# Moving one silu of the first chunk from the common activation stretch into a stretch of its own

### Which function is being tuned?

```python
xn = layernorm(x)                                  # the input of both branches
# recurrent branch, on layernorm(xn) * gamma + beta
u, z = split(xn2 @ in_proj_w)                      # two halves of 2048
u = silu(causal_conv4(u) + conv_b)
Bm = (u @ x_proj_w)[..., 16:]
delta = softplus(u @ dt_proj_w + dt_proj_b)
A = -exp(A_log)
h[t] = h[t-1] * exp(delta[t] * A) + u[t] * delta[t] * Bm[t]   # 16 states
y = sum_over_states(h) + u * D_param
s = (y * silu(z)) @ out_proj_w + xn
# other branch
g = silu(tanh(xn @ weight @ aux1 @ aux2 + bias))
out = x + s * g
```

### Which lines change?

Two entries of the placement tables. In the first chunk the silu of this chunk's own z is issued behind the decay of state 6 of the tile before its use (22) and no longer behind that of state 3 (19), where the silus of the conv and of the coming chunk's z stay. In tile 14 of that chunk the copies of z out of PSUM are issued behind states 7 and 8 and no longer behind 6 and 7. The silu of tile 15's z itself, which tile 14's table places behind state 1, stays. The work done is the same, on the same data.

```diff
 MORE = [
-    {"vs": (19,), "es": (19,), "zs": (19,), "uo": (13, 15)},
+    {"vs": (19,), "es": (22,), "zs": (19,), "uo": (13, 15)},
     {"rl": (6, 8), "dd": (8, 9), "u": (11, 12)},
     {"vs": (19,), "es": (19,), "zs": (19,)},
     {"g": (17,), "dd": (7, 10), "d": (4, 4)}]
 MNEXT = [
-    {"d": (6, 6), "rl": (7, 8), "ex": (8, 9), "ln": (9, 10),
+    {"eo": (7, 8), "d": (6, 6), "rl": (7, 8), "ex": (8, 9), "ln": (9, 10),
      "dd": (10, 11)},
     {"rl": (6, 9), "g": (17,)},
     {"dd": (9, 11)}]
```

### What did one profiled run look like?

The page is one execution under the profiler, slowest core; times in us unless marked ns, Lnnn a source line. Parts: engine busy times, 40 slices in busy tenths (PEclk is TensorE's granted clock), DMA queues, the critical chain, the costliest instruction groups (busy, mean ns, idle before and its releaser), DMA issues.

```text
span 3008.7 us, 37589 instructions; the slowest of 8 cores (2985.8 to 3008.7 us)
## 1 busy us (share of the span) xinstructions
PE 2342.6 (78%) x10048; PEld 963.0 (32%) x10048; DVE 2641.0 (88%) x1584; ACT 2064.0 (69%) x2690; POOL 2454.5 (82%) x844
## 2 busy tenths in 40 slices
PE   5976888878776777777868788788768778778789
PEld 3432333333232233222323333333323333333334
DVE  5756999999979999999889999999798998898961
ACT  5756777777767777777667777777666666666641
POOL 5767998898869888888878888888688988888842
PEclk9988999999998888888889999999879999999899
DMA  8885222233233222222132223212252232232234
GB/s 228 220 225 163 65 58 64 70 85 71 57 78 116 71 70 70 64 69 61 60 137 67 70 70 99 70 57 67 84 179 74 92 102 74 91 102 81 77 104 134
DMA packets 158371, 285.55 MB, mean 95 GB/s; under 512 B 76559, under 2 KB 78991, under 8 KB 156824
## 3 DMA queue, kind: packets, MB, share of 16 engines
q1 hardware_dynamic: 154712, 260.08, 27.5%
q0 software_dynamic: 3456, 23.07, 5.2%
HBM read 235.00 MB, written 92.15 MB: 109 GB/s over the span
## 4 chain that ended last, share of the span: by engine, by line
PE 32%; DVE 29%; issue 18%; ACT 13%; POOL 5%; DMA 3%; DVEq 1%; SPq 1%; ACTq 0%; POOLq 0%
DVE hb L855 23%; PE psf L1196 9%; PE psf L1265 7%; ACT psf L1074 6%; PE psf L1310 5%; POOL pbf L1504 4%; PE psf L1251 3%; PE psf L1298 3%; DVE dl L820 2%; PE psf L1215 2%; ACT uc L981 1%; DVE yb L833 1%; ACT L1074 1%; ACT zr L962 1%; DMA lnx<-x_tm 1%
## 5 line engine op out<-in xcount | busy, mean ns | idle before, releaser
L1504 POOL TENSOR_TENSOR pbf<-wu,brep 128x2048 bf16<-128x2048 bf16 x512 | 2076.8, 4065 | 318.1 <-DVE hb L855 298.6
L855 DVE TENSOR_TENSOR_SCAN hb<-psf,hst,pbf 128x1024 bf16<-128x1024 f32 x768 | 1749.9, 2331 | 113.6 <-ACT psf L1074 103.5
L1074 ACT ACTIVATE psf<-dl,aneg 128x1024 f32<-128x1024 f32 x1024 | 1134.4, 1113 | 453.3 <-DVE hb L855 436.7
L1265 PE MATMUL psf<-hb,idb 128*128 128x512 bf16 x2048 | 595.7, 422 | 401.7 <-DVE hb L855 401.0
L855 DVE TENSOR_TENSOR_SCAN hb<-psf,pbf 128x1024 bf16<-128x1024 f32 x256 | 568.6, 2271 | 62.5 <-ACT psf L1074 40.1
L1251 PE MATMUL psf<-uc,wdt 128*128 128x512 bf16 x2032 | 513.1, 416 | 134.3 <-ACT uc L981 128.7
L1265 PEld LDWEIGHTS psf<-hb,idb 128*128 128x128 bf16 x2048 | 188.1, 105 | 765.4 <-issue 657.4
L1196 PE MATMUL psf<-xh,win 128*128 128x512 bf16 x1536 | 392.8, 402 | 11.0 <-ACT uc L981 9.8
L1251 PEld LDWEIGHTS psf<-uc,wdt 128*128 128x128 bf16 x2032 | 211.2, 106 | 431.1 <-issue 240.7
L1215 PE MATMUL psf<-upre,cdg 128*128 128x512 bf16 x1024 | 234.9, 382 | 0.1
L1196 PEld LDWEIGHTS psf<-xh,win 128*128 128x128 bf16 x1536 | 157.4, 103 | 221.5 <-issue 66.9
(11 more groups left out here) (100 smaller groups left out, 1753.2 us busy)
## 6 DMA issues: line engine op xcount, KB each, us to landing
wdt<-wdt_sp SPq DMA_DIRECT2D x64, 512.0 KB, 3.7
win<-win_sp SPq DMA_DIRECT2D x48, 512.0 KB, 3.5
lnx<-x_tm SPq DMA_DIRECT2D x44, 512.0 KB, 4.2
brep<-b_sp SPq DMA_DIRECT2D x32, 512.0 KB, 6.3
out_tm<-lnx SPq DMA_DIRECT2D x32, 512.0 KB, 2.8
yb_sp<-yb SPq DMA_DIRECT2D x63, 256.0 KB, 3.5
cdg<-cd_sp SPq DMA_DIRECT2D x48, 256.0 KB, 3.0
sz_sp<-zr SPq DMA_DIRECT2D x48, 256.0 KB, 2.7
```

The source lines that it names most:

```text
L855: h.tensor_tensor_scan(hb[:, m % 8, :], decays(m), pbf[:, m // 2 % 3, s % 2, :], 0.0 if c == 0 else hst[:, j, s:s + 1], ALU.mult, ALU.add) ...
L1074: h.activation(decays(m), dl[:, q % 2, :], AF.Exp, scale=aneg[:, q % NJ, s:s + 1]).then_inc(a_da, 1)
L1265: x = h.matmul(yps[:, p * HT:(p + 1) * HT], idb[:], hb[:, m % 8, p * HT:(p + 1) * HT], start=(s == 0), stop=False)
L1504: h.tensor_tensor(pbf[:, m // 2 % 3], wu[:, q % 2, None, :].broadcast_to([128, 2, TS]), brep[:, 2 * k:2 * k + 2, :], ALU.mult).then_inc(g_ ...
```

### How long did it take before?

| | before |
|---|---|
| median of 3 runs (lowest, highest) | 3011.45 us (3010.27, 3084.87) |
| profiled execution: time, span of its slowest core | 3010.46 us, 3008.7 us |
| spans of the 8 cores | 2985.8 to 3008.7 us |
| granted TensorE clock, mean by core | 0.907 to 0.911 |
| busy: DVE, POOL, PE, ACT | 88%, 82%, 78%, 69% |
| busy from 600 to 700 us (first chunk): DVE, POOL, PE, ACT | 93.69, 90.79, 78.94, 78.95 us |
| ScalarE table loads at the silu of this chunk's z (`L955`) | 16, 1283 ns each |

### Faster or slower?

About level: a run takes 0.39% more time than it did.

| | before | after |
|---|---|---|
| median of 20 runs each, beside each other | 3012.23 us | 3024.75 us |
| ratio of times, with its 95% interval | | 1.0039 [1.0023, 1.0055] |
| spans of the 8 cores | 2985.8 to 3008.7 us | 2995.9 to 3017.7 us |
| granted TensorE clock, mean by core | 0.907 to 0.911 | 0.904 to 0.907 |
| the 13 tiles from the gate of tile 0 to that of tile 13, sum, mean of 8 cores | 517.1 us | 520.5 us |

The kernel became 0.4% slower; 0.39% of 3012 us are 11.7 us. In some executions the cores of a die show a lower granted clock and the time is some per cent longer; the medians are over all 20 executions, the ratio leaves those out, and tiles are read only from cores of a die without it. The last three rows come from the starts of the 16 gates (`yb<-psf,szr`, one for each tile) in VectorE's timeline of every core.

A forecast was written before the change was run, and what follows sets the result against it. The prediction took VectorE's scans to set the pace in the first chunk, the other chunks unchanged. Its terms, -13 + 14 + 3, made some 3 us slower: 3014 us, range 3001 to 3026.

The forecast's parts named there:

- the 13 ordinary tiles: First chunk, tiles of about 39.6 us: 13 us given back in 14 tiles, 12 to 16 us lost over 15 stretches.
- the two sides: First chunk: -13 us from the silu removed behind state 3 against +12 to +16 us from that added behind state 6.
- the common stretch: ScalarE behind the decay of state 3: removing one silu there gives VectorE 0.96 us back in 14 tiles, -13 us.
- The new stretch: ScalarE behind state 6's decay: load, silu, load back, about 3.6 us; 0.8 to 1.0 us shows, plus 0.1 to 0.2.
- The sum itself: First chunk, 15 added stretches behind the decay of state 6: +12 to +16 us in all.
- the size of tile 14: Tile 14, first chunk: silu lands behind ScalarE's wait for TensorE, ahead of the copy freeing delta's bank; about +3 us, once.
- a lead of 2.8 us: First chunk, state 7: its decay ended 2.8 us before its scan needed it, covering that much of about 3.6 us.

### Why was the prediction right in its range and wrong in its terms?

**The main cause.** The kernel became 11.7 us slower mostly because of tile 14 of the first chunk, which lost 7.8 us (52.8 to 60.6 us): the two halves of its delta product, which ran in one block, each came to wait for a copy of z, 3.43 and 2.51 us. With the change made in that tile alone, on the kernel before, the tile took 60.9 us, the 13 tiles ahead of it what they took before, and the kernel was 5.7 us over before (2 to 9); with that tile alone put back, the kernel was 1.2 us over before (-2 to 5). In the changed kernel the 13 ordinary tiles lost 3.5 us together.

**Right: that the two sides nearly cancel in an ordinary tile.** The silu taken out of the common stretch (a table load, the silus, a load back, behind state 3) was to give back 0.96 us; the gap ahead of the scan of state 4 fell from 1.86 to 0.92 us, which is 0.94. The new stretch was to leave 0.8 to 1.0 us as a gap ahead of the scan of state 7, and 0.1 to 0.2 us behind it by softplus steps without a lead; 0.76 us and about 0.2 us were measured, 1.04 us together from start to start. The ordinary tile went from 39.6 to 39.7 us.

The Trainium skill, page "ScalarE: Activation LUTs", section "What ACT_TABLE_LOAD costs", gives about 1283 ns for a table load and about 1380 ns for a drain with it, 2.66 us for each switch. This case's trace agrees with the load (1.28 us) and shows no time for a drain, and the trace decides here: the load at 662.24 starts 0.02 us after the decay ahead of it, and the silu starts 0.01 us after the load.

**Held by the width of the range: the time.** The forecast was 3 us slower, and the loss was 11.7 us. The measured 3024.75 us lie 1.25 us under the upper end of the range of 3001 to 3026 us, which reached from 10 us faster to 15 us slower; that the time fell inside, and on the slower side, is in part luck. The sum itself was also made a little too small: 0.9 to 1.2 us for each of 15 new stretches are 13.5 to 18 us, not 12 to 16, so that by its own terms the loss was 3.5 to 8 us.

**Wrong: the size of tile 14.** The prediction counted 16 tiles of about 39.6 us each, but tile 14 took 52.8 us already before, and tile 15 44.9; already then the scan of state 8 stood 6.08 us for the state sum, which TensorE makes behind the delta product. The tile lost 7.8 us where about 3 were forecast. The prediction held that ScalarE waits there for TensorE anyway, that the new stretch lands behind that wait, ahead of the copy that frees the bank for the delta product, and that this costs about 3 us. That much is there, and TensorE waits 3.43 us for the first copy. What was overlooked is the second copy, which the change moves from behind state 7 to behind state 8. At state 7 ScalarE's order has a softplus step that reads the first half of the delta product. So the second copy stands behind a step that waits for the first half, the second half needs the bank that this copy empties, and the halves, which ran as one block of 7.07 us, come one after the other, with a wait of 2.51 us between them. With the two copies moved alone, and every silu in its old place, tile 14 took 57.2 us instead of 52.8; in the changed kernel with the second copy alone put back it took 57.6 instead of 60.6. The place of the second copy is thus worth 3.0 us of tile 14's loss, measured in the changed kernel, and the rest, 4.8 us, goes with the stretch and the first copy behind it, which no run took apart, as the first copy waits for the silu in that stretch. This part too is more than the 3 us that were forecast. The second copy did not have to move as far as state 8: put behind state 7, right behind the first copy, it stands ahead of the softplus step.

The Trainium skill, page "TensorE: Matmul & The Clock Gate", section "Architectural detail: the array is 16× 32×32, not 1× 128×128", calls ScalarE's queue strictly first in, first out. The trace agrees: ScalarE stood idle for 5.21 us ahead of the softplus step at 839.78, while the copy at 841.40 had its input since TensorE's product of z, which began at 829.40 and took 1.89 us.

Behind the waits TensorE's clock was lower too. With the two copies moved alone, the 16 matmuls behind the wait of 2.51 us took 5.30 us on each of the eight cores, and on the slowest core the 16 ahead of it 3.62 us. The windows of its two halves, the column before the last two being the granted clock (`PEclk`):

```profile
core 7: us, PE busy (x) PEld busy (x) DVE busy (x) ACT busy (x) POOL busy (x), PEclk, DMA share, GB/s
828.62:832.24 3.62, 3.62 (x17) 1.47 (x15) 1.60 (x1) 0.00 (x0) 1.87 (x1) 1.00 0.00 0
834.75:840.05 5.30, 5.30 (x17) 2.09 (x18) 0.00 (x0) 0.46 (x1) 0.00 (x0) 0.68 0.01 3
```

After the change the first half took 4.91 us behind its wait of 3.43 us, on the slowest core, and the second 3.61 us. The windows of the two halves, and of the one block before:

```profile
834.70:839.60 4.90, 4.88 (x16) 1.79 (x16) 1.82 (x1) 0.00 (x0) 2.94 (x1) 0.73 0.00 0
842.10:845.70 3.60, 3.56 (x17) 1.69 (x18) 0.00 (x0) 0.50 (x1) 0.00 (x0) 1.00 0.02 5
```

```profile
828.70:835.60 6.90, 6.90 (x34) 3.13 (x33) 1.59 (x1) 2.93 (x4) 4.06 (x1) 1.00 0.01 2
```

0.68 and 0.73 are means of stretches at 1.2 and at 2.4 GHz; the block of before ran at 2.4 GHz throughout. After the change the second half took 5.30 us on four cores, whose tile 14 took 62.0 to 62.1 us, and 3.61 us on the other four, whose tile 14 took 58.8 to 60.1 us. So the same wait of 2.51 us is not always followed by the lower clock.

**Too small: the 13 ordinary tiles.** The ordinary tiles were to lose about 1 us (13 us given back, 14 us lost) and lost 3.5. At 0.1 us each they lose 1.3; the rest is mostly in tiles that take 41.1 to 41.4 us, up to four of the 13 on a core, 20 in all on the eight cores. In such a tile the product of z (`psf<-lnx,win`) runs at the lower clock (in the one below 0.50 was granted from 354.8 to 358.5 us, which is 1.2 GHz), its copy comes late, and the decay behind the copy leaves a gap on VectorE. One of them after, in TensorE's and VectorE's timeline:

```profile
354.86 3.62 PE L1196 MATMUL psf<-lnx,win 128*128 128x512 bf16 x8
```

```profile
360.54 2.29 DVE L855 TENSOR_TENSOR_SCAN hb<-psf,pbf 128x1024 bf16<-128x1024 f32 x1 [0.96 <-ACT psf L1074]
363.08 9.11 DVE L855 TENSOR_TENSOR_SCAN hb<-psf,pbf 128x1024 bf16<-128x1024 f32 x4 [0.25 <-ACT psf L1074]
```

In a tile at the higher clock (1.00 granted from 435.5 to 437.4 us) the same 8 matmuls took 1.89 us and left no gap. Before there were such tiles too, and not fewer, but their product took 3.0 to 3.3 us, their gap was about 0.4 us and the tile took 40.0 to 40.6 us. Why the gap became longer is read from the trace and was not isolated by a run: after the change TensorE stands idle for 2.27, 1.69 and 1.59 us ahead of that product, before for 2.28, 0.64 and 1.59 us in the tile that was compared, and the product then took 3.08 us.

### What carries over to other kernels?

When work is moved in an engine's fixed order, look at every item whose place changes, and ask of the item now ahead of it what that waits for: a short copy of 0.6 us behind a step that waited for TensorE made two product halves run one after the other. Look at the odd tiles first, those with a table of their own; here the 13 ordinary tiles lost 3.5 of 517 us, and one special tile made two thirds of the loss. An own stretch for one operation between table loads costs the operation and its two loads less the lead that the consumer has at that place: a lead of 2.8 us, as worked out from the rows of before, covered most of the 3.6 us, and what was left over, 1.04 us with the scans behind it, ate the 0.94 us that the common stretch had given back.

### What was not expected of the hardware?

A wait of 2.51 us of TensorE could cost more than its length: with the two copies alone moved by one state, the 16 matmuls behind it took 5.30 us instead of 3.62, at a granted clock of 0.68 instead of 1.00, and tile 14 lost 4.3 us. In the changed kernel four of the eight cores took 5.30 us behind the same wait, and the other four 3.61. A ScalarE table load followed the operation ahead of it and released the one behind it within 0.02 us, with nothing else in between.
